# Attention in four chunks: projecting two chunks with each weight as it lands, and preparing q two chunks ahead

## The edit

- Start: x of chunk 1 is loaded behind wq. q of chunks 0 and 1 is projected with wq, then k of both with wk, then v of both with wv (the second half of chunk 1's v comes after the first scores).
- In chunk n: k of chunk n+1 is projected behind the state update, v of n+1 behind the attention output, then x of n+2 and q, k of n+1 are transposed, and q of n+2 is projected ahead of the output projection y.
- The split x and the projections are in doubled tiles (`n % 2`); other tiles share memory differently.
- The scale of the output weights is folded into their split, and that split moves from ahead of chunk 0 into it, to behind the turned q and k.
- On VectorE the attention's low part and the split of x come ahead of the decoding; the column ratios move from chunk 2 to chunk 1.
- Banks are given out anew. Weight tiles of chunks 0 to 2 all use bank 6, where they used 6 and 7 in turn, and the first x maxima use bank 6 too. Tiles and maxima are spread differently over the places.
- The mask and the decay table are loaded ahead of the output weights and the packed words.

```diff
@@ -93,13 +93,13 @@
...
-BANK_OF = {"qT": 5, "s0": 0, "v": 0, "kT": 1, "s1": 1, "attn": 1, "q": 2, "s2": 2, "k": 3, "kv": 3, "ss": 3, "y": 4,
-           "s3": 5, "xT": 5,
+BANK_OF = {"xT": 4, "q": 3, "k": 5, "v": 0, "qT": 1, "kT": 2, "s0": 0, "s1": 1, "s2": 2, "s3": 3, "kv": 4, "attn": 7, "y": 5, "ss": 7,
+
+           ("xT", 0): 5, ("q", 0): 0, ("q", 1): 1, ("k", 0): 2, ("k", 1): 3, ("qT", 0): 5, ("v", 0): 7, ("kT", 0): 4, ("v", 1): 6,
+
...
-           "ey0": 2, "ey1": 3, "x2T0": 4, "x2T1": 5, "x2T2": 6, "x2T3": 7, "out0": 2, "out1": 3,
-
-           ("qT", 0): 4, ("s3", NC - 1): 3, ("attn", NC - 1): 0}
+           "ey0": 2, "ey1": 3, "x2T0": 4, "x2T1": 5, "x2T2": 6, "x2T3": 7, "out0": 2, "out1": 3}
@@ -111,20 +111,20 @@
 _tiles = [("gu", at) for at in range(GU_TILES)] + [("dn", at) for at in range(NI)]
 BESIDE = {}
 for _place, _count in (
-        [((1, 0), 1), ((1, 1), 2), ((1, 2), 2), ((1, 4), 2), ((2, 0), 2), ((2, 1), 2), ((NC - 1, 3), 3)]
+        [((1, at), 1) for at in range(5)] + [((2, 0), 2), ((2, 1), 2), ((2, 2), 2), ((NC - 1, 4), 3)]
...
 for _n in range(1, NC):
-    BESIDE.setdefault((_n, 3), []).append(("x_max", _n - 1))
+    BESIDE.setdefault((_n, 4), []).append(("x_max", _n - 1))
...
-BESIDE[NC - 1, 3].insert(2, ("w_max", 3))
-
-MAX_BANKS = {("w_max", 0): 7, ("w_max", 1): 1, ("w_max", 2): 5, ("w_max", 3): 2, ("v_max", 0): 3, ("v_max", 1): 2,
-             ("x_max", NC - 2): 0, ("x_max", NC - 1): 4}
+BESIDE[NC - 1, 4].insert(2, ("w_max", 3))
+
+MAX_BANKS = {("w_max", 0): 6, ("w_max", 1): 1, ("w_max", 2): 4, ("w_max", 3): 2, ("v_max", 0): 3, ("v_max", 1): 2,
+             ("x_max", 0): 6, ("x_max", 1): 6, ("x_max", NC - 2): 0, ("x_max", NC - 1): 4}
@@ -175,29 +175,33 @@
         for use in BESIDE.get(place, ()):
             if use in MAX_BANKS:
                 yield MAX_BANKS[use], use
+            elif place[0] in range(NC - 1):
+                yield 6, use
             else:
                 yield 6 + beside % 2, use
                 beside += 1
@@ -331,12 +335,12 @@
...
-    regions([("xT_hi", [P, NK, P], F32R), ("xT_lo", [P, NK, P], F32R)], [("v_row", [P, HALF], F32)])
-    regions([("qkv", [P, 3 * E], F32)], [("x1_own", [P, NO, E], F32)])
+    regions([("xT_hi", [P, 2, NK, P], F32R), ("xT_lo", [P, 2, NK, P], F32R)], [("x1_own", [P, NO, E], F32), ("v_row", [P, HALF], F32)])
+    regions([("qkv", [P, 2, 3 * E], F32)], [("x1_parts", [P, 2, NO, E], F32), ("x2p", [P, NO, E], F32)])
@@ -371,16 +375,16 @@
 
     load_x(0)
     load_weight(0, a["wq"])
+    load_x(1)
     load_weight(1, a["wk"])
     load_table(turns, decays, "turns_in")
     load_weight(2, a["wv"])
-    load_x(1)
-    sp.dma_start(m["gu_words"][:, :, :], a["gu_words"]).then_inc(s["gu_words_in"], 16)
-    sp.dma_start(m["rms_col"][:, :], a["rms_w"]).then_inc(s["rms_in"], 16)
-    sp.dma_start(m["wo_raw"][:, :, :], a["wo"]).then_inc(s["wo_in"], 16)
     sp.dma_start(m["mask"][:, :, :, :], a["masks"].rearrange("p (j g c) -> p j g c", j=HG, g=NG)).then_inc(s["mask_in"], 16)
     load_table(decays, TABLE_W, "decays_in")
     load_x(2)
+    sp.dma_start(m["rms_col"][:, :], a["rms_w"]).then_inc(s["rms_in"], 16)
+    sp.dma_start(m["wo_raw"][:, :, :], a["wo"]).then_inc(s["wo_in"], 16)
+    sp.dma_start(m["gu_words"][:, :, :], a["gu_words"]).then_inc(s["gu_words_in"], 16)
     load_x(3)
     sp.dma_start(m["dn_words"][:, :, :], a["dn_words"]).then_inc(s["dn_words_in"], 16)
     sp.dma_start(m["scale16"][:, :], a["scales"]).then_inc(s["scales_in"], 16)
@@ -446,19 +450,21 @@
...
         for k in ks:
-            act.wait_ge(s["wo_scaled"], k + 1)
-            nc.scalar.activation(m["wo_hi"][:, k, :], m["wo_raw"][:, k, :], ACT.Copy).then_inc(s["w_hi"], 1)
+            act.wait_ge(s["wo_in"], 16)
+            act.wait_ge(s["rms_in"], 16)
+            nc.scalar.activation(m["wo_hi"][:, k, :], m["wo_raw"][:, k, :], ACT.Copy, scale=m["rms_col"][:, k:k + 1])\
+                .then_inc(s["w_hi"], 1)
 
...
-        nc.scalar.activation(m["xT_hi"][:, :, :], in_groups("xT", n), ACT.Copy).then_inc(s["xT_hi_done"], 1)
...
 
     def projected(n, p):
         u = "qkv"[p]
         wait_full(act, u, n)
-        if u == "k" and n > 0:
-            act.wait_ge(s["kd_done"], n)
-        nc.scalar.activation(m["qkv"][:, p * E:(p + 1) * E], bank(u, n)[:, :], ACT.Copy).then_inc(drain(u, n), 1)
+        if n > 1:
+            act.wait_ge(s["kd_done"], n - 1)
+        nc.scalar.activation(m["qkv"][:, n % 2, p * E:(p + 1) * E], bank(u, n)[:, :], ACT.Copy).then_inc(drain(u, n), 1)
 
...
-            projected(n + 1, 0)
-            if n == 0:
-                output_weight_hi((0, 1))
+        beside(n, 0)
+        if n == 0:
+            projected(1, 2)
+        elif n + 1 < NC:
             projected(n + 1, 1)
-            if n == 0:
-                output_weight_hi((2, 3))
-        beside(n, 0)
+        beside(n, 1)
         if 0 < n < NC - 1:
             x1_root(n - 1)
-        beside(n, 1)
         wait_full(act, "attn", n)
         nc.scalar.activation(m["o_hi"][:, :, :], in_groups("attn", n), ACT.Copy).then_inc(s["o_hi_done"], 1)
         act.wait_ge(s["o_lo_done"], n + 1)
         nc.scalar.activation(m["sq"][:, :, :], in_groups("attn", n), ACT.Square).then_inc(drain("attn", n), 1)
         if n == NC - 1:
             x1_root(n - 1)
-        if n + 1 < NC:
+        if 0 < n < NC - 1:
             projected(n + 1, 2)
         if n + 2 < NC:
             x_hi(n + 2)
+        if n + 1 < NC:
+            turned_out(n + 1, "qT")
+            turned_out(n + 1, "kT")
+        if n == 0:
+            output_weight_hi(range(NK))
         beside(n, 2)
-        if n == NC - 2:
-            turned_out(n + 1)
+        if n + 2 < NC:
+            projected(n + 2, 0)
+        beside(n, 3)
         wait_full(act, "ss", n)
         nc.scalar.activation(m["rms"][:, 0, n:n + 1], bank("ss", n)[:, 0:1], ACT.Sqrt, bias=eps, scale=1.0 / E)\
             .then_inc(drain("ss", n), 1)
-        if n + 1 < NC and n != NC - 2:
-            turned_out(n + 1)
-        beside(n, 3)
         beside(n, 4)
 
 
@@ -518,18 +523,16 @@
     nc.scalar.activation(m["ident16"][:, :], m["ident_ones"][:, 0, :], ACT.Copy).then_inc(s["ident16_set"], 1)
     x_hi(0)
     weight_hi(0)
+    projected(0, 0)
+    x_hi(1)
     weight_hi(1)
-    weight_hi(2, range(0, NK // 2))
-    projected(0, 0)
-    weight_hi(2, range(NK // 2, NK))
+    projected(1, 0)
     projected(0, 1)
-
-    wait_full(act, "v", 0)
-    x_hi(1)
+    weight_hi(2)
+    projected(1, 1)
+    turned_out(0, "qT")
     projected(0, 2)
-
-
-    turned_out(0)
+    turned_out(0, "kT")
     for n in range(NC):
         chunk(n)
     x1_root(NC - 1)
@@ -676,49 +679,60 @@
...
+    def rotate(n, p):
+
+        wait_drained(pool, "qk"[p], n)
+        x1v, x2v, rot, products = rotation(m, n, p)
+        if n > 0:
+            pool.wait_ge(s["rot_done"], turns_done(n, p) - 2)
+        for i, (x, f) in enumerate(products):
+            nc.gpsimd.tensor_tensor(rot[:, i], x, f, ALU.mult).then_inc(s["rot_a"], 1)
+        pool.wait_ge(s["rot_a"], 4 if n == 0 else 8 * n - 4 + 4 * (p + 1))
+        nc.gpsimd.tensor_tensor(x1v, rot[:, 0], rot[:, 1], ALU.add).then_inc(s["rot_done"], 1)
+        nc.gpsimd.tensor_tensor(x2v, rot[:, 2], rot[:, 3], ALU.subtract).then_inc(s["rot_done"], 1)
...
     pool.wait_ge(s["turns_in"], 16)
-    rotate(0)
-    pool.wait_ge(s["decays_in"], 16)
...
+    rotate(0, 0)
+    rotate(1, 0)
+    keys_decayed(0)
+    rotate(1, 1)
+    keys_decayed(1)
+    for n in range(1, NC - 1):
+        state_decayed(n)
+        rotate(n + 1, 0)
+        rotate(n + 1, 1)
+        if n + 1 < NC - 1:
+            keys_decayed(n + 1)
+        state_added(n)
 
@@ -783,11 +797,15 @@
...
                            (m["wo_hi"][:, k, :], m["wo_lo"][:, k, :], m["wo_raw"][:, k, :]))
-            nc.vector.tensor_tensor(lo, raw, hi.bitcast(F32), ALU.subtract).then_inc(s["w_lo"], 1)
+            if p < 3:
+                nc.vector.tensor_tensor(lo, raw, hi.bitcast(F32), ALU.subtract).then_inc(s["w_lo"], 1)
+            else:
+                nc.vector.scalar_tensor_tensor(lo, raw, m["rms_col"][:, k:k + 1], hi.bitcast(F32), ALU.mult, ALU.subtract)\
+                    .then_inc(s["w_lo"], 1)
 
...
-    def output_weights_scaled():
-
-        dve.wait_ge(s["wo_in"], 16)
-        dve.wait_ge(s["rms_in"], 16)
-        for k in range(NK):
-            nc.vector.tensor_scalar(m["wo_raw"][:, k, :], m["wo_raw"][:, k, :], m["rms_col"][:, k:k + 1], None,
-                                    ALU.mult).then_inc(s["wo_scaled"], 1)
@@ -893,38 +903,35 @@
 
     def chunk(n):
         if n > 0:
-            residual_of(n - 1)
+            residual_sum(n - 1)
         masked(n)
         wait_full(dve, "kv", n)
...
         if n > 0:
+            residual_variance(n - 1)
             normalise_of(n - 1)
-
-        if n < 2:
-            decode_values(n)
-        if n == 2:
+        attention_lo(n)
+        if n + 2 < NC:
+            x_lo(n + 2)
+        if n == 0:
```

(217 more changed lines are left out.)

## The computation

```python
def _L0_attn_ref(x, Wq, Wk, Wv, Wo, rms_w):          # x: [4, 512, 512], H = 16 heads of D = 32, CHUNK = 128
    q = (x @ Wq).reshape(B, T, H, D)
    k = (x @ Wk).reshape(B, T, H, D)
    v = (x @ Wv).reshape(B, T, H, D)
    q = _rotary(q)
    k = _rotary(k)
    q, k, v = (t.transpose(0, 2, 1, 3) for t in (q, k, v))
    attn = _lightning_attn(q, k, v, _build_slopes(H))
    attn = attn.transpose(0, 2, 1, 3).reshape(B, T, E)
    attn = _rms_norm(attn, rms_w)
    return attn @ Wo

# _lightning_attn, one chunk of 128 tokens after the other:
def step(kv, qkv):
    qi, ki, vi = qkv
    inter = jnp.einsum('bhcd,bhde->bhce', qi * q_decay[None, :, :, None], kv)
    scores = jnp.einsum('bhcd,bhsd->bhcs', qi, ki) * dmask[None]
    intra = jnp.einsum('bhcs,bhse->bhce', scores, vi)
    kv_new = r_C[None, :, None, None] * kv + jnp.einsum('bhcd,bhce->bhde', ki * k_decay[None, :, :, None], vi)
    return (kv_new, inter + intra)
...
x = _layernorm(x + _L0_attn_ref(x, ...), axis=-1)     # the stage that is changed
x = _layernorm(x + _L0_xattn_ref(x, fside_BxS2xS2_0, ctx_1024), axis=-1)   # two int8-quantised linear layers
x = _layernorm(x + _L0_ffn_ref(x, gate_up_packed, ...), axis=-1)           # weights unpacked from FP4
return x
```

## Where the time went without the edit

| what | value |
|---|---|
| time, median of 2 runs | 187.34 us (186.97 to 187.71) |
| the profiled execution's own time | 188.51 us |
| its span, slowest core (core 4) | 186.7 us |
| spans of all cores | 180.5 to 186.7 us |
| mean granted clock of the cores | 0.962 to 0.985 |
| busy on core 4: TensorE / VectorE / ScalarE / GpSimd | 153.7 / 136.9 / 103.5 / 60.1 us |

### Its profile

How to read it: one execution, slowest core, us unless ns; L and a number is a source line. 1 busy time by engine, 2 the same in 40 slices (tenths; PEclk the granted TensorE clock), 3 DMA queues, 4 the chain that set the end, 5 groups by cost and what they waited for, 6 DMA issues and landing times.

```text
span 186.7 us, 3285 instructions; the slowest of 8 cores (180.5 to 186.7 us)
## 1 busy us (share of the span) xinstructions
PE 153.7 (82%) x1175; PEld 121.0 (65%) x1177; DVE 136.9 (73%) x283; ACT 103.5 (55%) x214; POOL 60.1 (32%) x81
## 2 busy tenths in 40 slices
PE   0079699799999999996997768986888999999820
PEld 0057387678788988885884344553646999999600
DVE  0065485796379644997898999889398989997663
ACT  3072634325144543340368775696488987877852
POOL 0000273960494028200003996545030043320100
PEclk9999879999999999999999999999699999999975
DMA  4899996000000110303000000000000000000002
GB/s 81 178 281 271 377 273 238 0 0 4 2 2 5 39 74 0 116 0 112 4 0 4 0 0 0 0 5 0 0 0 0 4 0 4 2 0 4 0 2 112
DMA packets 3616, 10.22 MB, mean 55 GB/s; under 512 B 912, under 2 KB 1040, under 8 KB 3344
## 3 DMA queue, kind: packets, MB, share of 16 engines
q1 hardware_dynamic: 3456, 9.88, 17.7%
q10 hardware_dynamic: 144, 0.13, 0.4%
HBM read 9.48 MB, written 0.52 MB: 54 GB/s over the span
## 4 chain that ended last, share of the span: by engine, by line
PE 62%; DVE 19%; DMA 7%; ACT 4%; SPq 3%; issue 2%; POOL 2%; DVEq 0%
PE ps L1337 15%; PE ps L1624 12%; DMA raw<-in_wv 7%; PE ps L1608 6%; PE ps L1452 4%; SPq L364 3%; PE ps L1496 3%; PE ps L1367 2%; DVE masked L886 2%; PE ps L1350 2%; PE ps L1437 2%; PE ps L1458 2%; PE ps L1383 2%; DVE rows L1001 2%; PE ps L1405 2%
## 5 line engine op out<-in xcount | busy, mean ns | idle before, releaser
L689 POOL TENSOR_TENSOR rot<-qkv,tab 128x128 f32<-128x128 f32 x28 | 14.3, 541 | 44.8 <-ACT qkv L461 41.2
L1337 PE MATMUL ps<-wqkv_hi,xT_hi 128*128 128x512 f32 x48 | 21.3, 444 | 4.1 <-ACT wqkv_hi L445 2.9
L1624 PE MATMUL ps<-x2T_hi,gu 128*128 128x256 f32 x88 | 22.4, 293 | 0.2 <-ACT x2T_hi L618 0.2
L1624 PE MATMUL ps<-x2T_lo,gu 128*128 128x256 f32 x88 | 21.7, 282 | 0.0
L627 ACT ACTIVATE ps<-ps,ratio_cols 128x256 f32<-128x256 f32 x49 | 19.3, 450 | 4.0 <-PE ps L1624 3.7
L1337 PE MATMUL ps<-wqkv_lo,xT_hi 128*128 128x512 f32 x48 | 20.2, 421 | 0.0
L1337 PE MATMUL ps<-wqkv_hi,xT_lo 128*128 128x512 f32 x48 | 18.5, 416 | 0.0
L886 DVE TENSOR_TENSOR masked<-ps,mask 128x512 f32<-128x512 f32 x16 | 9.9, 682 | 10.2 <-PE ps L1405 10.2
L1624 PEld LDWEIGHTS ps<-x2T_hi,gu 128*128 128x128 f32 x88 | 16.6, 191 | 0.8 <-issue 0.4
L764 POOL TENSOR_TENSOR h_lo<-h,h_hi 128x256 fp32r<-128x256 f32 x10 | 7.6, 782 | 28.3 <-DVE h_hi L1223 28.3
L1624 PEld LDWEIGHTS ps<-x2T_lo,gu 128*128 128x128 f32 x88 | 16.6, 191 | 0.0
(11 more groups left out here) (189 smaller groups left out, 384.7 us busy)
## 6 DMA issues: line engine op xcount, KB each, us to landing
xb<-in_x SPq DMA_DIRECT2D x4, 256.0 KB, 14.9
raw<-in_wq SPq DMA_DIRECT2D x2, 512.0 KB, 9.6
raw<-in_wk SPq DMA_DIRECT2D x2, 512.0 KB, 11.9
raw<-in_wv SPq DMA_DIRECT2D x2, 512.0 KB, 13.3
wo_raw<-in_wo SPq DMA_DIRECT2D x1, 1024.0 KB, 16.6
mask<-in_masks SPq DMA_DIRECT2D x1, 1024.0 KB, 19.1
w<-in_w SPq DMA_DIRECT2D x2, 512.0 KB, 3.6
gu_words<-in_gu_words SPq DMA_DIRECT2D x1, 704.0 KB, 14.5
```

The costliest lines, as they stand in the source:

```text
L689: nc.gpsimd.tensor_tensor(rot[:, i], x, f, ALU.mult).then_inc(s["rot_a"], 1)
L1337: last = nc.tensor.matmul(bank(u, n)[:, :], x[:, k, :], w[:, k, :], start=(ks[0] == 0 and at == 0), stop=(ks[-1] == NK - 1 and at == len(o ...
L1624: step = nc.tensor.matmul(bank(kind, it, k)[:, 0:OWN], m["gu"][:, it if kind == "gate" else NI + it, k * P:(k + 1) * P], part[:, k, :], st ...
```

## Measured

New time over old: 1.045, so slower.

The changed kernel takes 196.15 us (median of 11 runs, 193.4 to 197.06), the kernel before 186.76 us (10 runs, 186.02 to 188.43). The ratio is 1.045, with a 95% interval of 1.040 to 1.050: slower. Every ratio here leaves out the runs in which a die shows a lower granted clock or the time lies over 1.5% above the fastest of the same kernel, so it can differ a little from the quotient of the medians. The profiled execution took 193.62 us, its slowest core spans 191.8 us.

A forecast was written before the change was run, and what follows sets the result against it. TensorE was taken to bound the attention stage up to about 85 us. From 187.3 us, 2.7 gained at the start and 4.2 net of new waits (6.4 less 2.2) gave 188.8 us, between 184.2 and 191.5.

The forecast's parts named there:

- the second tile of each pair in chunk 2: Chunk 2, bank 6: each pair's second tile waits 0.7 to 1.2 us for the first's eviction, 2.9 us together.
- the maximum behind a tile: Chunk 0, bank 6: the x maximum waits behind its weight tile, adding 0.7 us.
- the tile behind the maximum: Chunk 2, bank 6: the first weight tile waits about 0.7 us for the maximum behind the decoding.
- the w maximum behind the x maximum: Chunk 3: the first w maximum waits 1.1 us for VectorE's x maximum ahead of the scores.
- The first failed step: Up to the last masking: 2.2 us off 6.4 us of new waits for overlap and VectorE's wait, leaving 4.2 net.
- The 1.29 us for which VectorE had waited for TensorE: Ahead of the last masking: VectorE's 1.29 us wait before the change, a reason that not all new waits arrive.
- The gain at the start: Start through chunk 0: y ends near 46 us as before with one projection more behind it, 2.7 us gained.
- Both waits: Chunk 0: x2's split waits behind the attention output and the output-weight split holds y; no size given.
- the 1.0 us for decoding: Chunk 1: its first tile waits about 1 us for the decoding that now ends in each chunk's last steps.

## Review

### Why the prediction was wrong

**The main cause of the measured loss is that weight tiles and maxima shared one PSUM bank.** In chunks 0 to 2 of the changed kernel they all use bank 6, and TensorE may fill it only when the use before is drained. That makes six waits with 5.0 us in a stretch in which the kernel before had none. With the instructions untouched and only banks reassigned, the changed kernel took 187.8 us instead of 196.15, its ratio to before 1.0055 instead of 1.045: 7.4 us of the 8.4 by the ratios. And the kernel before, with nothing changed but its tiles and the first two x maxima put into bank 6, took 194.6 us against 186.95.

**The waits were forecast, what they cost was not.** The prediction listed the second tile of each pair in chunk 2 (0.7 to 1.2 us each), the maximum behind a tile (0.7), the tile behind the maximum (0.7) and the w maximum behind the x maximum (1.1): 5.4 us, of which 5.0 were measured. An eviction of 597 ns with a hand-over on each side is a wait of 0.7 us, with another ScalarE copy ahead of it 0.9 to 1.3. The first failed step came after: 2.2 us were taken off, as overlapped or absorbed by slack ahead of the last masking. Nothing was absorbed. TensorE was the engine that set this stretch before, with no wait from 45 to 84 us, so a wait put on it delays everything behind. Spreading the banks took 4.8 us of waits away and shortened the stretch from the first to the last scores by 5.7 us, 59.4 to 53.7. Putting the tiles of the kernel before into one bank added 4.5 us of waits and 5.4 us of stretch. So a wait cost about 0.2 us more than its row says. Two lines of the changed kernel show where that can come from: behind a tile without a wait the next matmul starts 0.20 us after the tile's start, ahead of its end, and a wait is counted only from that end.

```profile
63.35 0.40 PE L1353 MATMUL ps<-ident,values 128*128 128x128 f16 x4
63.55 0.48 PE L1461 MATMUL ps<-wo_lo,o_hi 128*128 128x512 f32 x1
```

The 1.29 us for which VectorE had waited for TensorE ahead of the last masking was taken as slack to be used up. It was the sign that TensorE led, and in the changed kernel the same wait is 1.90 us.

**The gain at the start did not arrive: the second failed step.** The prediction counted 2.7 us, one projection more done when chunk 0's output projection y ends, near 46 us as before. It was read from the core that the page shows, the slowest, where the clock stood at 0.73 from 20 to 25 us. Only two of the eight cores lost clock there. In the mean of the cores the first scores began at 29.85 us before and at 29.9 after. By then the changed kernel has half a projection more behind it, 1.4 us, not 2.7. Chunk 0 then gives that back: TensorE waits 1.2 us for x of chunk 2, split behind the attention output, and 1.3 us for the output weights, split behind the turned q and k. Both waits were foreseen in words, and nothing was put down for them. With y and the turned q and k of chunk 1 done, TensorE could go on at 42.6 us before and at 45.6 after in the mean of the cores (45.5 us before on the core that the page shows): 3.0 us later for the one projection more, which costs 2.75. The 2.7 us of gain were nothing. Splitting both earlier, and nothing else, brought 2.3 us by the ratios (192.65 us instead of 196.15). With the banks spread as well the kernel took 186.76 us, the same as before. So the new order gained nothing that can be measured, even with these two faults mended.

**The clock was left out of the price of the waits.** The banks are worth 5.7 us of stretch in the cores whose clock held, and 7.4 us in the kernel's time. In the profiled execution three of eight cores fell to a granted clock of half, the level of 1.2 GHz, at the turn to chunk 2, and their stretch is 1.5 to 2.9 us longer. Core 3 of the changed kernel in stretches of 2 us (length, busy PE, PEld, DVE, ACT, POOL, granted clock, DMA, GB/s):

```profile
62.00:64.00 2.00, 2.00 (x15) 1.48 (x14) 1.86 (x5) 0.26 (x1) 1.82 (x5) 1.00 0.68 242
64.00:66.00 2.00, 0.69 (x5) 0.42 (x4) 0.93 (x3) 0.60 (x1) 0.00 (x0) 1.00 0.06 25
66.00:68.00 2.00, 1.15 (x12) 0.79 (x16) 0.92 (x3) 0.71 (x2) 0.00 (x0) 0.71 0.00 0
68.00:70.00 2.00, 2.00 (x33) 1.78 (x34) 0.11 (x1) 0.48 (x1) 0.00 (x0) 0.50 0.00 0
70.00:72.00 2.00, 2.00 (x9) 2.00 (x10) 2.00 (x4) 0.00 (x0) 0.00 (x0) 0.50 0.00 0
72.00:74.00 2.00, 2.00 (x7) 1.53 (x7) 1.75 (x4) 0.00 (x0) 0.00 (x0) 0.59 0.00 0
```

TensorE was busy for 1.84 of the 4 us from 64 us on, where three of the waits stand in a row, and the clock fell at their end. What was slowed is the work behind them: the 32 scores matmuls took 2.0 us from the start of the first to the start of what follows them, against 1.1 on core 5, which had the same waits and kept its clock. With the banks spread no core lost clock in this stage of the profiled execution, and the mean granted clock of all cores in the timed runs rose from 0.971 to 0.981, that of before being 0.980. The Trainium skill, "TensorE: Matmul & The Clock Gate", Part 1 on the clock gate, has the full clock as something that activity has to release and idling takes away. The three falls behind the waits agree with that; that five cores kept the clock through the same waits shows that it does not follow each wait.

How much of the 1.7 us between 5.7 and 7.4 is the clock was not isolated, but the spans of the cores bear on it. In the mean of all cores and of the runs in the ratio, the span is 191.6 us for the changed kernel and 184.0 with the banks spread: 7.5 us as well, so the rest is not only a matter of which core is slowest. A mean granted clock lower by 0.010 over a span of about 190 us is about 1.9 us of full-speed work, an estimate that would fill the rest. In the kernel before with all its tiles in bank 6, whose waits lie apart from each other, no core lost clock there. Its time rose by 7.6 us for 5.4 us of stretch, but the mean span of its cores only by 6.0 us (182.2 to 188.3) at the same mean clock, 0.980. The other 1.6 us are the slowest core's distance from the mean of the cores, 4.1 us instead of 2.5, in three runs only; why it grew is open.

**The range.** It held 184.2 to 191.5 us, and 196.15 us lies 4.7 us above it. The sum with nothing absorbed and nothing gained at the start, the 5.4 us of bank waits and the 1.0 us for decoding (0.3 us was measured) on 187.3, would have been 193.7 us. Above that stand the hidden part of each wait and what the clock cost.

### What to carry to other kernels

In this kernel a use of a PSUM bank waits until the use before it is drained, so a change of the bank assignment can be a change of the critical path: for each use, ask who drains the use before it and whether that drain can have ended. The Trainium skill, "Perfetto Trace Analysis", section "Matmuls", has a rule for independent groups of matmuls: let them rotate through different banks, so that the eviction of one overlaps the next. The runs agree, with a price: in chunks 1 and 2 one bank for a pair of tiles beside each other was a wait of 0.7 to 1.3 us per pair, two banks none to 0.2. Where one engine's chain is unbroken, count every new wait on it in full; another engine's idle time waiting for it is no slack. And read a gain at the start from all cores, not from the slowest one of a page.

### What the runs showed of the hardware

In the changed kernel the same instructions with the same three waits of 0.7 to 0.8 us in a row (core 3: 64 to 67 us) kept the full clock on five cores and lost it on three. On core 3 the fall came right behind them and lasted into the first projection of chunk 2, though TensorE was busy throughout from 68 us on. In the kernel before, two of eight cores lost clock while weights landed (22 to 26 us), and in the new order, in which TensorE has more to do there, none did, in one profiled execution of each.
